# Second attention unrolled by batch: three score bank pairs, contexts packed by DMA, one normalisation and output projection per batch half

### What does this kernel compute?

```python
x = x + _L0_attn_ref(_layernorm(x), ...)
x = x + _L0_ffn_ref(_layernorm(x), ...)
x = x + _L1_attn_ref(_layernorm(x), W_k, W_v, W_o)
x = x + _L1_ffn_ref(_layernorm(x), ...)

def _L1_attn_ref(x, W_k, W_v, W_o):
    H = 16; dk = D // H; inv_sqrt_dk = 1 / sqrt(dk)
    Q = (x @ W_k.T).reshape(B, S, H, dk).transpose(0, 2, 1, 3)
    sq_norm = sum(Q * Q, axis=-1, keepdims=True)
    dot = einsum('bhsk,bhtk->bhst', Q, Q)
    scores = -(sq_norm - 2.0 * dot + sq_norm.transpose(0, 1, 3, 2)) * inv_sqrt_dk
    attn = softmax(scores, axis=-1)
    context_q = einsum('bhst,bhtk->bhsk', attn, Q)
    merged = einsum('hkd,hvd->hkv', W_k.reshape(H, dk, D), W_v.reshape(H, dk, D))
    attn_out = einsum('bhsk,hkv->bhsv', context_q, merged) * inv_sqrt_dk
    return attn_out.transpose(0, 2, 1, 3).reshape(B, S, D) @ W_o.T
```

### What does the change do?

The eight units run batch by batch (four groups of heads of batch 0, then of batch 1) in straight code. Within a unit all key tiles of the first half of the queries come first, then those of the second half; one context bank (6) serves both halves in turn, copied out by VectorE in between. Banks 0 to 5 are three pairs for scores, and bank 7 alone serves the side work. The value operand has 24 columns of ones instead of one, so each head's row sums arrive on 8 partitions or more. Contexts and row sums of four heads are moved by eight DMAs per half into two tiles that hold all 16 heads on 128 partitions. Per batch and half there is one reciprocal, one product and one output projection with all heads; the last half takes the reciprocal as exp(-ln(s)) on ScalarE with one correction step on VectorE. The small projection weights are loaded before every unit rather than every second one.

```diff
-        a1 = sb("a1", [P, GROUPS, GH, 32])
-        gg = sb("gg", [P, GROUPS, D])
+        a1 = sb("a1", [P, P])
+        gg = sb("gg", [P, D])
...
-        zs = pacc[:, 0, :, :].rearrange("p h c -> p (h c)")
-        rz = pacc[:, 1, :, :].rearrange("p h c -> p (h c)")
-        zn = zz[:, :, :].rearrange("p h c -> p (h c)")
+        zs = pacc
+        zp = zz[:, :, :].rearrange("p h c -> p (h c)")
+        zsum = wpr[:, :, :].rearrange("p t d -> p (t d)")
...
-        SUM_AT, OUT_AT, HEADS_AT, PROJ_AT, NORM_AT = (2, 4), (10, 12), 16, (18, 20), 24
+        NB1 = BATCH * GROUPS
+        HEADS_AT, PROJ_AT, NORM_AT = 2, (4, 9), (5, 10)
...
-            dve.memset(qv[:, :, :, :, :].rearrange("p b t h j -> p (b t h j)"), 0.0).then_inc(s_qv, 1)
+            dve.memset(qv[:, :, :, :, :].rearrange("p b t h j -> p (b t h j)"), 1.0).then_inc(s_qv, 1)
...
-        def scores1_pe(pe, u, b, j, first):
-            t, sbk, hp = j // 4, j // 2 % 2, j % 2
+            dve.tensor_scalar(qv[:, u % 2, :, :, 0:DK],
+                              qtm[:, b * TB:(b + 1) * TB, g * GH * DK:(g + 1) * GH * DK].rearrange("p t (h k) -> p t h k", k=DK),
+                              1.0, None, ALU.mult).then_inc(s_qv, 1)
+
+        def sides1_dve(dve, u, hf, bank):
+            cc, w = cst[:, C_COL:C_COL + 6], u % 2
+            c = slice(hf * BLK, (hf + 1) * BLK)
+            dve.wait_ge(s_nm, 2 * u + hf + 1)
+            dve.tensor_copy(hi1[:, w, c], banks[:, bank, :]).then_inc(s_hi, 1)
+            dve.wait_ge(s_hi, 2 * u + hf + 1)
+            for k, t in enumerate((r1, l1)):
+                dve.tensor_scalar(t[:, w, c], hi1[:, w, c], cc[:, 3 * k + 1:3 * k + 2], cc[:, 3 * k + 2:3 * k + 3], ALU.mult, ALU.add)\
+                   .then_inc(s_rl, 1)
+            for k, t in enumerate((r1, l1)):
+                dve.wait_ge(s_rl, 8 * u + 4 * hf + k + 1)
+                dve.scalar_tensor_tensor(out=t[:, w, c], in0=banks[:, bank, :], scalar=cc[:, 3 * k:3 * k + 1], in1=t[:, w, c],
+                                         op0=ALU.mult, op1=ALU.add).then_inc(s_rl, 1)
+
+        def scores1_pe(pe, u, j):
+            i, hp = divmod(j, 2)
+            sbk, t = divmod(i, TB)
+            w, n = u % 2, NSLOT * u + j
             if j == 0:
                 pe.wait_ge(s_rl, 8 * (u + 1))
-                pe.wait_ge(s_qv, u + 3)
-            if not (first and j < 2):
-                pe.wait_ge(s_exp1, NSLOT * u + j - 1)
-            for h in (2 * hp, 2 * hp + 1):
-                hr = slice(32 * h, 32 * h + 32)
-                mm = pe.matmul(banks[:, h, :], l1[hr, b, t * P:(t + 1) * P], r1[hr, b, sbk * BLK:(sbk + 1) * BLK], start=True, stop=True)
+            if n > 2:
+                pe.wait_ge(s_exp1, n - 2)
+            for k in range(2):
+                hr = slice(32 * (2 * hp + k), 32 * (2 * hp + k) + 32)
+                mm = pe.matmul(banks[:, 2 * (n % 3) + k, :], l1[hr, w, t * P:(t + 1) * P], r1[hr, w, sbk * BLK:(sbk + 1) * BLK], start=True, stop=True)
             mm.then_inc(s_st1, 1)
...
-        def pv1_pe(pe, u, b, i, first):
-            t, sbk = divmod(i, 2)
-            pe.wait_ge(s_exp1, NSLOT * u + 2 * i + 2)
-            if t == 0 and not first:
-                pe.wait_ge(s_zs, 2 * (u - 1) + sbk + 1)
+        def pv1_pe(pe, m):
+            u, i = divmod(m, 2 * TB)
+            t = i % TB
+            pe.wait_ge(s_exp1, 2 * m + 2)
+            if t == 0:
+                pe.wait_ge(s_qv, u + 2)
+                if m:
+                    pe.wait_ge(s_zs, m // TB)
             for h in range(GH):
-                mm = pe.matmul(banks[32 * h:32 * h + 32, 4 + sbk, :], qv[:, b, t, h, :],
-                               prob[:, (2 * i + h // 2) % NP1, h % 2 * BLK:(h % 2 + 1) * BLK],
+                mm = pe.matmul(banks[32 * h:32 * h + 32, 6, :], qv[:, u % 2, t, h, :],
+                               prob[:, (2 * m + h // 2) % NP1, h % 2 * BLK:(h % 2 + 1) * BLK],
                                start=(t == 0), stop=(t == TB - 1))
             mm.then_inc(s_pv1, 1)
...
-        def exp1_act(act, u, j, first):
-            act.wait_ge(s_st1, NSLOT * u + j + 1)
-            if not (first and j < NP1):
-                act.wait_ge(s_pv1, 2 * TB * u + j // 2 - 3)
-            act.activation(prob[:, j % NP1, :], banks[:, 2 * (j % 2):2 * (j % 2) + 2, :].rearrange("p b c -> p (b c)"), ACT.Exp,
+        def exp1_act(act, n):
+            act.wait_ge(s_st1, n + 1)
+            if n >= NP1:
+                act.wait_ge(s_pv1, n // 2 - 3)
+            act.activation(prob[:, n % NP1, :], banks[:, 2 * (n % 3):2 * (n % 3) + 2, :].rearrange("p b c -> p (b c)"), ACT.Exp,
...
-        def sums1_pe(pe, u, hf):
-            pe.wait_ge(s_zs, 2 * u + hf + 1)
-            if hf == 0:
-                pe.wait_ge(s_rl, 8 * u + 8)
-            pe.matmul(banks[:, 6 + hf, :], cst[:, C_SEL:C_SEL + P], zs[:, hf * BLK:(hf + 1) * BLK], start=True, stop=True).then_inc(s_sum1, 1)
-
-        def sums1_dve(dve, u):
-            for hf in range(2):
-                c = slice(hf * BLK, (hf + 1) * BLK)
-                dve.wait_ge(s_pv1, 2 * TB * u + 2 * TB - 1 + hf)
-                if not isinstance(u, int) or u > 0:
-                    dve.wait_ge(s_zn, 2 * u)
-                dve.tensor_copy(zs[:, c], banks[:, 4 + hf, :]).then_inc(s_zs, 1)
-            for hf in range(2):
-                c = slice(hf * BLK, (hf + 1) * BLK)
-                dve.wait_ge(s_sum1, 2 * u + hf + 1)
-                dve.reciprocal(rz[:, c], banks[:, 6 + hf, :]).then_inc(s_rz, 1)
-                dve.wait_ge(s_rz, 2 * u + hf + 1)
-                if not isinstance(u, int) or u > 0:
-                    dve.wait_ge(s_op1, 2 * u)
-                dve.tensor_tensor(zn[:, c], zs[:, c], rz[:, c], ALU.mult).then_inc(s_zn, 1)
-
-        def out1_pe(pe, u, g, hf):
-            w = gg[:, g, :] if isinstance(g, int) else gg[:, bass.ds(g, 1), :].rearrange("p o d -> p (o d)")
-            pe.wait_ge(s_zn, 2 * u + hf + 1)
+        def store1_dve(dve, u, hf):
+            k = 2 * u + hf
+            dve.wait_ge(s_pv1, TB * (k + 1))
+            if k >= 4:
+                dve.wait_ge(s_zd[k % 4], 128 * (k // 4))
+            dve.tensor_copy(zs[:, u % 2, hf, :], banks[:, 6, :]).then_inc(s_zs, 1)
+
+        def pack1_sp(sp, u, hf):
+            b, g = divmod(u, GROUPS)
+            k = 2 * u + hf
+            sp.wait_ge(s_zs, k + 1)
+            if b == 1:
+                sp.wait_ge(s_op1, hf + 1)
+            c = slice(hf * BLK, (hf + 1) * BLK)
+            for h in range(GH):
+                to = slice((g * GH + h) * DK, (g * GH + h + 1) * DK)
+                sp.dma_start(zp[to, c], zs[32 * h:32 * h + DK, u % 2, hf, :]).then_inc(s_zd[k % 4], 16)
+                sp.dma_start(zsum[to, c], zs[32 * h + DK:32 * h + 2 * DK, u % 2, hf, :]).then_inc(s_zd[k % 4], 16)
+
+        def wait_packed(e, b, hf):
+            e.wait_ge(s_zd[hf], 128 * 2 * (b + 1))
+            e.wait_ge(s_zd[2 + hf], 128 * 2 * (b + 1))
+
+        def norm1_dve(dve, b, hf):
+            c = slice(hf * BLK, (hf + 1) * BLK)
+            wait_packed(dve, b, hf)
+            dve.reciprocal(zsum[:, c], zsum[:, c]).then_inc(s_rz, 1)
+            dve.wait_ge(s_rz, 2 * b + hf + 1)
+            dve.tensor_tensor(zp[:, c], zp[:, c], zsum[:, c], ALU.mult).then_inc(s_zn, 1)
+
+        def out1_pe(pe, b, hf, bank):
+            pe.wait_ge(s_zn, 2 * b + hf + 1)
+            if b == 0:
+                pe.wait_ge(s_rl, 8 * (GROUPS + hf + 1))
             for t in range(4):
                 c = hf * BLK + t * P
-                mm = pe.matmul(banks[:, 6 + hf, t * P:(t + 1) * P], zn[:, c:c + P], w, start=True, stop=True)
+                mm = pe.matmul(banks[:, bank, t * P:(t + 1) * P], zp[:, c:c + P], gg[:, :], start=True, stop=True)
             mm.then_inc(s_op1, 1)
 
-        def out1_dve(dve, u, b):
-            for hf in range(2):
-                dve.wait_ge(s_op1, 2 * u + hf + 1)
-                xs = x[:, b * TB + 4 * hf:b * TB + 4 * hf + 4, :].rearrange("p t d -> p (t d)")
-                dve.tensor_tensor(xs, banks[:, 6 + hf, :], xs, ALU.add).then_inc(s_x1, 1)
-
-        def attention1(e, unit):
-
-            def group(g, first, last):
-                for b in range(BATCH):
-                    unit(e, 2 * g + b, b, g, first and b == 0, last and b == 1)
-            group(0, True, False)
-            with e.Fori(1, GROUPS - 1) as g:
-                group(g, False, False)
-            group(GROUPS - 1, False, True)
-
-        def unit1_pe(pe, u, b, g, first, last):
-            for j in range(NSLOT):
-                scores1_pe(pe, u, b, j, first)
-                if j >= 3 and j % 2:
-                    pv1_pe(pe, u, b, j // 2 - 1, first)
-                if j == 1 and not first:
-                    pv1_pe(pe, u - 1, 1 - b, 2 * TB - 1, first)
-                if j in SUM_AT and not first:
-                    sums1_pe(pe, u - 1, SUM_AT.index(j))
-                if j in OUT_AT and not first:
```

(230 more changed lines are left out.)

1 line of the change is left out of this document (removed).

### What does the profiler show before the change?

One profiled execution on the slowest core, in us unless ns is written; L12 is line 12 of the kernel. 1 busy time (PEld: TensorE's weight loads), 2 busy tenths in 40 slices (PEclk: granted clock), 3 DMA queues, 4 the chain that ended last, 5 costly groups with the idle time before them and its releaser, 6 DMA issues.

```text
span 1298.5 us, 17287 instructions
## 1 busy us (share of the span) xinstructions
PE 1161.7 (89%) x5970; PEld 638.7 (49%) x5970; DVE 855.1 (66%) x1624; ACT 708.2 (55%) x941; POOL 540.7 (42%) x445
## 2 busy tenths in 40 slices
PE   4799999999999999999856689999999959999998
PEld 2455545555545555545434423333333326787876
DVE  5576776776776686776543515554343557999999
ACT  3354455454455444445312178888888838566664
POOL 1356565556565555565610000000000013787876
PEclk9799999999999999999965789999999978999999
DMA  3110111111111111111200000000000000221210
GB/s 106 24 39 23 33 39 31 32 39 31 25 39 31 31 40 31 31 33 30 52 1 0 1 3 1 1 3 1 2 0 1 1 1 1 100 82 65 75 54 33
DMA packets 25924, 37.80 MB, mean 29 GB/s; under 512 B 11444, under 2 KB 14148, under 8 KB 24828
## 3 DMA queue, kind: packets, MB, share of 16 engines
q1 hardware_dynamic: 25852, 36.87, 10.9%
HBM read 18.96 MB, written 1.11 MB: 15 GB/s over the span
## 4 chain that ended last, share of the span: by engine, by line
PE 54%; DVE 28%; issue 10%; ACT 5%; POOL 1%; DMA 1%; DVEq 0%; SPq 0%; ACTq 0%
PE banks L901 8%; PE banks L892 6%; PE banks L378 6%; PE banks L323 6%; PE banks L304 5%; DVE qb L1171 5%; DVE mxa L542 4%; PE banks L363 4%; PE banks L364 3%; DVE banks L547 3%; PE banks L397 3%; ACT prob L910 2%; PE banks L387 2%; DVE kb L527 2%; DVE zz L577 2%
## 5 line engine op out<-in xcount | busy, mean ns | idle before, releaser
L656 POOL TENSOR_TENSOR pacc<-pacc,prob 128x1024 f32<-128x1024 f32 (+3 forms) x160 | 274.5, 1716 | 72.9 <-ACT prob L468 63.4
L910 ACT ACTIVATE prob<-banks 128x1024 f32<-128x1024 f32 x256 | 249.3, 1025 | 55.9 <-PE banks L892 55.9
L468 ACT ACTIVATE prob<-banks 128x1024 f32<-128x1024 f32 x192 | 155.9, 812 | 194.4 <-PE banks L364 193.5
L1204 POOL TENSOR_TENSOR ka<-prob,qb 128x512 fp32r<-128x512 f32 x108 | 165.1, 1550 | 60.1 <-ACT qb L1154 33.3
L378 PE MATMUL banks<-prob,v 128*64 128x512 f32 (+3 forms) x768 | 166.4, 512 | 1.6 <-POOL prob L647 1.6
L363 PE MATMUL banks<-qa,ka 128*128 128x512 f32 (+3 forms) x384 | 157.4, 418 | 2.0 <-ACT prob L468 1.3
L858 POOL TENSOR_TENSOR sq<-sq 64x512 f32<-64x512 f32 x8 | 8.3, 1035 | 334.3 <-DVE sq L854 334.3
L323 PE MATMUL banks<-ka,qa 128*128 128x512 f32 (+3 forms) x384 | 110.1, 398 | 39.6 <-DVE mxa L542 32.4
L901 PE MATMUL banks<-prob,v 128*32 128x512 f32 x1024 | 138.1, 612 | 0.6 <-ACT prob L910 0.6
L647 POOL TENSOR_SCALAR_AFFINE_SELECT prob<-prob 128x256 f32<-128x256 f32 x128 | 52.2, 408 | 197.7 <-ACT prob L468 197.6
L1160 ACT ACTIVATE prob<-banks,w 128x512 f32<-128x512 f32 x144 | 94.5, 686 | 70.9 <-PE banks L1122 70.7
(11 more groups left out here) (192 smaller groups left out, 1754.8 us busy)
## 6 DMA issues: line engine op xcount, KB each, us to landing
qb<-qa SPq DMA_DIRECT2D x64, 128.0 KB, 2.3
ka<-ka SPq DMA_DIRECT2D x64, 128.0 KB, 2.3
prob<-gate_rows SPq DMA_DIRECT2D x8, 1024.0 KB, 4.8
w<-in_experts SPq DMA_DIRECT2D x9, 514.0 KB, 3.5
wqkv<-in_wqkv SPq DMA_DIRECT2D x16, 193.0 KB, 2.4
x<-in_x SPq DMA_DIRECT2D x4, 256.0 KB, 3.9
out<-x SPq DMA_DIRECT2D x4, 256.0 KB, 2.2
wpr<-in_wpr SPq DMA_DIRECT2D x1, 512.0 KB, 6.0
```

Source lines behind the costliest of these rows:

```text
L468: act.activation(pr[:, j % NRING, :, 0:wd], banks[:, 0:2, 0:wd], ACT.Exp, scale=SCALE0).then_inc(s_exp, 1)
L656: pool.tensor_tensor(pacc[:, sbk, :, o:BLK], pacc[:, sbk, :, o:BLK], pr[:, j % NRING, :, 0:wd], ALU.add).then_inc(s_padd, 1)
L910: act.activation(prob[:, j % NP1, :], banks[:, 2 * (j % 2):2 * (j % 2) + 2, :].rearrange("p b c -> p (b c)"), ACT.Exp, scale=2 * SCALE1).t ...
L1204: pool.tensor_tensor(act2[1][:, tb % 2, i, :], hid[:, tb % 2, i, :], act2[0][:, tb % 2, i, :], ALU.subtract).then_inc(s_hlP, 1)
```

### What were the times without the change?

| what | value |
|---|---|
| median of three runs | 1301.98 us |
| the profiled execution's own time | 1300.24 us |
| its span in the profile | 1298.5 us |
| PE (TensorE matmul) busy | 1161.7 us, 89% |
| DVE (VectorE) busy | 855.1 us, 66% |
| ACT (ScalarE) busy | 708.2 us, 55% |
| 256 exponentials of the second attention (L910) | 249.3 us busy, mean 1025 ns |
| stretch 880 to 920 us, all in the second attention | PE 39.01 us busy, DVE 17.59, ACT 33.11, granted TensorE clock 1.00 |
| one reciprocal of 128x512 (L929) | 3354 ns |
| copies of a tile within the chip by DMA (qb from qa) | 2.3 us from issue to landing |

### What was expected?

TensorE and ScalarE, taking turns at two score bank pairs, were taken to bound the second attention. Seven units save 46 us, the last 3, the tail adds 1: 1302 - 46 - 3 + 1 = 1254 us, range 1245 to 1268.

### Did it help?

Faster: a run takes 3.2% less time than it did.

The changed kernel takes 1258.16 us, the median of four runs (1254.26 to 1260.46), against 1300.6 us for the kernel before, the median of four runs in the same rounds. The ratio is 0.9675, interval 0.9645 to 0.9705.

A forecast was written before the change was run, and what follows sets the result against it.

The forecast's parts named there:

- what bounds the stage: Second attention: TensorE and ScalarE take turns at two score bank pairs; afterwards both need 30 to 31 us per unit, about 31.5 coupled.
- 0.4 us for each change of the context bank: Each unit: TensorE loses some 0.4 us at each of two context bank changes, which must be copied out first.
- The sum 1302 - 46 - 3 + 1 = 1254: Whole kernel: seven units save 46 us, the last about 3, the tail grows about 1, giving 1254 us.
- the 1 us that the forecast gave the setup: Setup before the second attention's first score: claimed to become 1 us shorter.
- the removed work: Second attention: two sums (1.05 each) leave every unit, two output projections (1.09 each) most, 4.3 us of the 38.
- about 2.3 us for the third pair: Second attention: a third score bank pair keeps two slots queued for ScalarE during TensorE side work; about 2.3 us per unit.
- 1287 us were expected: Removed matmuls put back, three pairs kept: TensorE is the limit, seven units grow by 4.3 us each, about 1287 us.
- the forecast's saving of 49 us in this stage: Second attention: seven units save 6.6 us each, 46 us; the last, without preparation, about 3.
- The tail: After the last value product, 12.1 us: loses sums and reciprocals, gains a transfer, logarithm, exponential and three products; about 1 us longer.
- The feared wait: Context bank changes: VectorE still busy some 3.3 us, sixteen times, costs 53 us; with longer tail 1311 us; chance slower 0.02.

### Why was the prediction right, and which of its terms were not?

The second attention runs as eight units, each four heads of one batch. A unit is sixteen steps, and a step is two score slots (matmuls by TensorE into a bank pair, emptied by one exponential of ScalarE) and one value product. In a free step TensorE waits for nothing and has no side job; it takes 1.62 us. Side jobs are TensorE's work for the next unit or for the sums and outputs, placed between steps.

**The cause of the gain.** The kernel went from 1300.6 to 1258.2 us, and nearly all of it lies between the first score and the last value product of the second attention, which fell from 301.8 to 258.1 us. The steady unit fell from 38.1 to 31.45 us. Two parts carry this. Putting each of them back alone, and then both, shows how much each does:

| steady unit, us | removed matmuls stay out | put back |
|---|---|---|
| three score pairs | 31.45 | 34.14 |
| two score pairs | 35.25 | 37.77 |

The third bank pair is worth 3.8 us per unit (3.6 with the matmuls in place), the removed sum and projection matmuls 2.7 (2.5 with two pairs). In whole kernels: with two pairs instead of three the changed kernel took 1282.35 us, with the matmuls alone put back 1278.77, with both 1303.36. The two losses, 24 and 21 us, add up to the 45 us of both together. In the profiled executions the stretch from the first score to the last value product took 285.5 us with two pairs, 279.2 with the matmuls put back and 302.6 with both, against 258.1 in the changed kernel and 301.8 before. So the main cause is the third bank pair, 3.8 us of a unit, and the removed TensorE work is the rest, 2.7 us. The order of the two rests on the unit lengths; in the times of whole kernels their intervals overlap. The diff also lets each value product follow its exponentials by two steps instead of one. With two pairs that is worth nothing that shows, but three pairs were only run with it, so the 3.8 us is that of the third pair together with this distance.

**Right: what bounds the stage.** The forecast said that TensorE and ScalarE took turns at the two bank pairs, and that both would need 30 to 31 us per unit afterwards, with about 31.5 after coupling. It measured 31.45. Kept to two pairs, the changed kernel had units of 35.25 us and its exponentials waited 46.0 us for scores, against 22.0 with three, so the turn-taking is shown. Engine by engine both came a little under the forecast: ScalarE does its exponentials at 0.92 us each when they queue, 29.5 us for 32. TensorE has sixteen free steps of 1.62 us, 25.9, and the five steps with side jobs in the unit from 820.78 us took 2.34, 2.48, 2.28, 2.49 and 2.28 us, 3.8 us more than free ones: about 29.7 us (an estimate). The forecast had 30.6 us for TensorE, mostly because it counted 0.4 us for each change of the context bank. The coupling was therefore nearer 1.8 us than the 0.9 us that was left for it, and the two errors nearly cancelled in the total, which is luck. The range of 1245 to 1268 us held the 1258.16. The sum 1302 - 46 - 3 + 1 = 1254 leaves out the 1 us that the forecast gave the setup; with it, it would be 1253.

**The term that was mis-sized: the removed work.** The forecast took the two sums and two projections at their full 4.3 us per unit and left only about 2.3 us for the third pair. That step failed: the work measured 2.5 to 2.7 us and the pair 3.6 to 3.8. A side job shown with 1.06 to 1.09 us lengthens a free step by only 0.87 to 0.90, since the scores behind it take 0.43 us instead of 0.62. And part of that falls into waits for ScalarE: ordinary steps of the changed kernel take 1.83 us where TensorE alone needs 1.62, so against them a side job adds 0.66 to 0.69 us, and four of them 2.7. The wrong split did not spoil the time of the unit, because the forecast built that from what remains on the engines and not from this difference. The same error showed when the matmuls were put back: 1287 us were expected and 1278.8 measured.

**Missed: the change of batch.** The forecast had no term for it. Where batch 1 begins, the output projection of batch 0 stands in TensorE's queue ahead of further scores and waits for the packed sums to arrive and be inverted. From the timeline of the changed kernel (SPq is the queue that issues DMAs):

```profile
869.94 0.64 SPq L933 DMA_DIRECT2D zz<-pacc  x1
...
874.64 0.62 SPq L934 DMA_DIRECT2D wpr<-pacc  x1
...
876.71 3.35 DVE L943 RECIPROCAL wpr<-wpr 128x512 f32<-128x512 f32 x1 [3.92 <-DMA wpr<-pacc]
...
880.10 0.69 DVE L945 TENSOR_TENSOR zz<-zz,wpr 128x512 f32<-128x512 f32 x1
...
880.85 1.16 PE L953 MATMUL banks<-gg,zz 128*128 128x128 f32 x8 [0.97 <-DVE zz L945]
...
906.12 1.13 PE L953 MATMUL banks<-gg,zz 128*128 128x128 f32 x8 [0.39 <-DVE qb L880]
```

Eight transfers are issued 0.67 us apart, the last lands by 876.71, the reciprocal takes 3.35 us and the product 0.69, and TensorE stands still for 0.97 us. The second projection stands still for 0.39 us, for a step of VectorE's preparation of the next unit. The two units around this point take 33.18 and 32.35 us, 2.6 us more than two steady ones, about what these two waits and two projections at some 0.7 us each above an ordinary step come to. The last unit has 1.01 us of waiting and one projection of 1.16. The first full unit was 1.2 us longer than the steady one; the granted clock was 0.58 between 756 and 760 us and 1.00 after. Together these are about 6 us, enough for the 5.3 us by which the forecast's saving of 49 us in this stage exceeds the measured 43.7. The split is not exact: the kernel before had a stretch at the low clock as well.

**The tail was near.** About 1 us longer was forecast, 1.7 was measured (12.1 to 13.8 us). The end of the changed kernel's attention:

```profile
1008.45 0.69 DVE L922 COPY pacc<-banks 128x512 f32<-128x512 f32 x1 [3.13 <-PE banks L905]
...
1009.17 0.62 SPq L933 DMA_DIRECT2D zz<-pacc  x1
...
1013.84 0.62 SPq L934 DMA_DIRECT2D wpr<-pacc  x1
1015.90 0.63 ACT L988 ACTIVATE rall<-wpr 128x512 f32<-128x512 f32 x1 [10.34 <-DMA wpr<-pacc]
1016.56 0.63 ACT L990 ACTIVATE rall<-rall 128x512 f32<-128x512 f32 x1
...
1018.67 0.69 DVE L1020 TENSOR_TENSOR zz<-zz,wpr 128x512 f32<-128x512 f32 x1
...
1019.42 2.08 PE L953 MATMUL banks<-gg,zz 128*128 128x128 f32 x8 [11.03 <-DVE zz L1020]
```

The eight issues take from 1009.17 to 1014.5, the first ScalarE step starts at 1015.90, and from there to the projection's start it is 3.5 us. Issuing and landing, 6.7 us, is half of the tail. The Trainium skill, Trainium Kernel Development and Optimization, section Key Constraints, says that several issuing engines share the same DMA engines and that spreading issues over them saves only the issue time; here the issue time is what the trace shows, 5.3 us of one queue for 16 KB each. Whether two queues would shorten it was not tried.

**The setup went the other way.** From the heads of the first unit to the first score, 1 us less was expected, and it was 2.2 us more in the profiled execution: the same four matmuls of the heads (L835 before, L836 after) took 1.92 us instead of 1.05, and the granted clock between 720 and 760 us was 0.64 against 0.70, so more of the time at the lower of its two levels, 1.2 and 2.4 GHz. The changed kernel with two pairs instead of three, whose setup code is the same, had 0.75 there, 1.05 us for these matmuls and 14.0 us from their start to the first score, against 14.1 before. So the setup code can run as fast as the old one, but no faster: the 1 us was not there. With three pairs and the matmuls put back the clock was 0.65, with two pairs and the matmuls 0.63, and the four matmuls took 1.92 us in both. Whether the change makes the low clock more frequent at this point stays open with one trace of each kernel.

**The feared wait did not come.** The way to the other side was that the one context bank, which must be copied out 16 times before it is reused, would stall TensorE behind VectorE. In the waits of the changed kernel between 750 and 1000 us this is all the waiting of TensorE for that copy (us in total, times, longest):

```profile
PE banks L905 <- DVE pacc L922: 0.3, 1, 0.3
```

VectorE was free ahead of the copies (in the same view the copy waited for the last product 14 times, 90.5 us in all), and two score slots lie between the last product of one half and the first of the next. A step across such a change took 1.90 us instead of 1.83, so the 0.4 us that the forecast's sum had for each change was too much as well.

### What carries over to other kernels?

Where one engine fills banks and another empties them, count the bank pairs that side work can be bridged with before counting instructions: here a third pair (with the value products two steps behind) gave 3.8 us per unit, and removing four side jobs of 1.06 to 1.09 us from TensorE gave 2.7. The Trainium skill, Perfetto Trace Analysis, section Matmuls, says to rotate independent matmul groups through different PSUM banks, so that the emptying of one overlaps the matmuls of the next; the runs agree, as going from two pairs to three took a unit from 35.25 to 31.45 us. Price removed work by how much longer a step with it is than a step without, in the trace, and count what falls into waits that are there in any case. Build the forecast from what stays on each engine.

### What was not expected of the hardware?

- A PE busy share of 39.93 us in 40 held hidden waits: the kernel with the sum and projection matmuls put back did 4.6 us more shown work per unit (16.2 and 15.8 us over seven units) at 39.7 us of 40, and its unit grew by only 2.7 us. The wait shows in the weight load inside the score group (0.22 us per step), not in an idle gap of PE.
- An exponential of 128x1024 shows 1025 ns when it runs alone, and 0.92 us each when the next is already queued (1.83 us per pair in the last unit).
- A transfer of 8 partitions by 2 KB occupied the issuing queue for 0.62 us, with 0.67 us from one to the next. Eight of them are 5.3 us ahead of the landing.
